# Rotary projections of q and k: two products a batch with even and odd members split over the tile, in place of four

## The chip, the cores and the metric

The kernel runs on one core of one Trainium2 chip. The metric is the device time of one execution in microseconds (us); less is better. The engines are TensorE (PE in the rows, PEld for its weight loads), VectorE (DVE), ScalarE (ACT), GpSimd (POOL) and SyncE (SP), which here only issues DMAs. Each runs its own list of instructions in order and waits for the others by semaphores.

## The reference, cut to what matters

Eight sequences of 512 rows with 128 features. The rows are normalized (`xn`), and then two branches are computed and joined: 16-head causal attention with a head size of 8, whose q and k are turned by a rotary embedding, and a mixture of 8 experts of which each row uses 2.

```python
KQV = jnp.einsum('bsd,ed->bse', X, W_KQV)
K, Q, V = jnp.split(KQV, [D, 2 * D], axis=-1)
def _rope(x, freqs):
    xr = x[..., ::2]
    xi = x[..., 1::2]
    yr = xr * cos - xi * sin
    yi = xr * sin + xi * cos
    return jnp.stack([yr, yi], axis=-1).reshape(x.shape)
scores = jnp.einsum('bhqd,bhkd->bhqk', Q, K) / sqrt(d)
...
x = x + s * g        # s: attention of xn, g: silu(xn + experts(xn))
```

Only the products of q with k enter the scores, so the order of the 8 members of a head doesn't matter as long as q and k share it.

## The kernel before

The whole order is written out by hand. `timeline()` (line 74) makes a table of stages i = -2 to 9 of 40 steps each, and every engine walks the same table and takes the events that are its own. In a stage i from 0 to 7 PE makes, at every step, one tile of key-by-query scores of batch i (L953), which ACT exponentiates (L600), and one tile of query-by-key scores of batch i + 1 (L982), of which DVE takes the row maxima (L795). Each of the two kinds has two PSUM banks in turn, so PE may be two tiles ahead of its reader. Between them the events of the step run: products of probabilities with v ("pv", L1020), expert tiles ("F", "H", "H2", "lift", "glu": 72 tiles over stages 1 to 5, 15 a stage) and the preparation of q and k of a batch that is two stages ahead.

That preparation is what the change touches. For batch b it lies in stage b - 2, at steps 11 to 14 (batches 0 and 1: stages -2 and -1, steps 1 to 4), as four events `Q(b, c)`. Each is one float32 product of a 128x128 weight with 512 columns (L1049) into one of three PSUM banks of a ring that nine kinds of events share, and one DVE product with a table (L850): c = 0 is q times cos, c = 1 is q with the members of each pair swapped times a sin table that carries the sign, c = 2 and 3 are the same for k. Then, by the helper `cut` (L345) and by ACT, in steps 15 to 21: `sum` (POOL adds the two halves, 128x1024, L349), `hi` (ACT rounds to bfloat16, L629), `rest` (POOL, L352), `mid` (ACT, L632) and `low` (POOL, L355). For batch 2 DVE does the three parts of POOL. The tile `parts` with three bfloat16 parts goes to DRAM at step 22 (L415, one DMA of 128 partitions, 786,432 bytes, in runs of 1 KB) and comes back as stacks of rows `qs` and `ks` at steps 25 and 39 (L431, nine DMAs for each half of the heads, rows of 8 KB on 24, 16 or 8 partitions).

SP waits for `low` before the store, and at step 25 for the landing of the store. Behind it in SP's list stand loads of expert rows (`xs`, L449, issued five steps ahead of the event F that transposes them on PE, L1085) and stores of expert results (L452). ACT has the copy of F's bank to `slot` (L668) behind `hi` in step 16, and PE's next expert product (L1092) waits for that copy. `scatter` events (L550, 64 indirect DMAs on POOL) begin in step 5 of stage -1, behind the `sum` of batch 1; the first expert tile of stage 1 waits for all 64. The first scores of stage -1 wait for `routed`, the end of a long chain of small DVE operations (`route`, L751 to L784) that follows the logits (L994), and these stand behind the products of batch 0 in PE's list.

Of the kernel before, what the change touches and what calls it, by code (L numbers as in the profile page):

```python
# [16 lines left out]
P = 128  # L17
# [6 lines left out]
NG = H // HG  # L24
HALF = H // 2
VC = 16
LIMIT, ALPHA, EPS, THETA = 7.0, 1.702, 1e-5, 10000.0
# [43 lines left out]
def timeline():  # L71
# [7 lines left out]
    def put(i, k, name, which):  # L79
        at[i + k // STEPS][k % STEPS].append((name, which))  # L80
# [4 lines left out]
    for b in range(B):  # L85
# [3 lines left out]
        if b >= 2:  # L89
            put(i, q0 - 3, "xq", b)  # L90
        for c in range(4):
            put(i, q0 + c, "Q", (b, c))
        for name, k in (("sum", 4), ("hi", 5), ("rest", 7), ("mid", 8), ("low", 10)):
# [106 lines left out]
def atleast(eng, sem, n):  # L200

    if n > 0:
        eng.wait_ge(sem, n)
# [3 lines left out]
def build(nc, x_h, wq_h, wv_h, wo_h, cos_h, sin_h, scale_h, gate_w_h, gate_b_h, w1_h, b1_h, w2_h, b2_h, out_h):  # L207
    ctx = ExitStack()
    with ctx:
        def sb(name, shape, dt=F32):  # L210
            return ctx.enter_context(nc.sbuf_tensor(name, shape, dt))
# [10 lines left out]
        b2 = weights[:, :, B2_AT:B1_AT].bitcast(BF16)  # L222
        wq, wv, wo = sb("wq", [P, 4 * P]), sb("wv", [P, D]), sb("wo", [P, D])
        cos, sin = sb("cos", [P, S]), sb("sin", [P, S])
# [7 lines left out]
        qk_sin = sb("qk_sin", [P, 2, S])  # L232
        parts = sb("parts", [P, 2, 3, S], BF16)
        xp = sb("xp", [P, S])
# [54 lines left out]
        def dram(name, shape, dt=F32):  # L289
            return nc.dram_tensor(name, shape, dt).ap()  # L290
# [4 lines left out]
        y_d = dram("y_d", (NF * P, D))  # L295
        parts_d = dram("parts_d", (2, 2, 3, DH, H * S), BF16)
        m_d = dram("m_d", (2, 3, HALF * S), BF16)
# [47 lines left out]
        def cut(engine, by, name, b):  # L345

            if name == "sum":
                by.wait_ge(roped, NTH["Q", (b, 3)])
                engine.tensor_tensor(qk[:, :, :], qk[:, :, :], qk_sin[:, :, :], ALU.add).then_inc(qk_sum, 1)  # L349
            elif name == "rest":  # L350
                by.wait_ge(hi_done, NTH["hi", b])
                engine.tensor_tensor(qk[:, :, :], qk[:, :, :], parts[:, :, 0, :], ALU.subtract).then_inc(rest_done, 1)  # L352
            elif name == "low":
                by.wait_ge(mid_done, NTH["mid", b])
                engine.tensor_tensor(parts[:, :, 2, :], qk[:, :, :], parts[:, :, 1, :], ALU.subtract).then_inc(low_done, 1)  # L355

# [4 lines left out]
        def _(sp):  # L361
# [24 lines left out]
            for i, k, events in steps():  # L386
                for name, a in events:
                    if name == "xv":

                        if a == 0:  # L390
                            sp.wait_ge(xnT_out, 16 * B)
                        sp.wait_ge(ready["Q"], NTH["Q", (min(a + 1, B - 1), 3)])
                        sp.dma_start(xp[:, :], xnT_d[:, a * S:(a + 1) * S]).then_inc(xv_in, 16)
# [16 lines left out]
                    elif name == "parts":  # L410
                        sp.wait_ge(low_done, NTH["low", a])

                        for half in range(2):
                            atleast(sp, stack_in[a % 2][half], STACK_LOADS * 16 * (a // 2))
                        sp.dma_start(parts_d[a % 2].rearrange("a c d (h q) -> (d h) (a c) q", h=H),  # L415
                                     parts[:, :, :, :].rearrange("p a c q -> p (a c) q")).then_inc(parts_out, 16)
                    elif name == "stack":
                        b, half = a
                        sp.wait_ge(parts_out, 16 * (b + 1))
                        if b < 2:  # L420
# [9 lines left out]
                        for t, row, qk_at, lo, n in loads:  # L430
                            sp.dma_start(t[b % 2][row:row + DH * n, h0:h0 + HALF, :],  # L431
                                         src[qk_at, lo:lo + n, :, h0 * S:(h0 + HALF) * S].rearrange("c d x -> (c d) x")
                                         ).then_inc(stack_in[b % 2][half], 16)
# [137 lines left out]
        def _(act):  # L571
# [30 lines left out]
            for i, k, events in steps():  # L602
                if 0 <= i < B:
                    exponentials(i, k)
                for name, a in events:
# [20 lines left out]
                    elif name == "hi":  # L626
                        act.wait_ge(qk_sum, NTH["sum", a])
                        atleast(act, parts_out, 16 * a)
                        nc.scalar.copy(parts[:, :, 0, :], qk[:, :, :]).then_inc(hi_done, 1)  # L629
                    elif name == "mid":  # L630
                        act.wait_ge(rest_done, NTH["rest", a])
                        nc.scalar.copy(parts[:, :, 1, :], qk[:, :, :]).then_inc(mid_done, 1)  # L632
                    elif name == "rowt":
# [46 lines left out]
        def _(dve):  # L680
# [118 lines left out]
            for i, k, events in steps():  # L799
                for name, a in events:  # L800
# [42 lines left out]
                    elif name == "Q":  # L843
                        b, c = a
                        dve.wait_ge(ready["Q"], NTH["Q", a])
                        if c == 0:

                            atleast(dve, low_done, b)
                        dst, tab = ((qk, cos), (qk_sin, sin))[c % 2]
                        v.tensor_tensor(dst[:, c // 2, :], ring_bank((name, a)), tab[:, :], ALU.mult).then_inc(roped, 1)  # L850
                    elif name == "H2":
# [264 lines left out]
def rope_tables():  # L1116

    inv = (1.0 / np.float32(THETA) ** (np.arange(0, DH, 2, dtype=np.float32) / np.float32(DH))).astype(np.float32)
    f = np.arange(S, dtype=np.float32)[None, :] * inv[:, None]
    cos, sin = np.cos(f.astype(np.float64)), np.sin(f.astype(np.float64))  # L1120
    cos = np.repeat(cos, 2, axis=0)
    sin = np.stack([-sin, sin], axis=1).reshape(DH, S)
    return tuple(np.ascontiguousarray(np.repeat(t, H, axis=0).astype(np.float32)) for t in (cos, sin))

# [30 lines left out]
```

## Time and profile before

| | us |
|---|---|
| median of 3 runs | 591.52 (587.86 to 595.41) |
| the profiled execution | 590.32 |
| its span, first to last instruction | 588.5 |
| mean granted TensorE clock | 0.925 of full speed |

The span is what the rows below count in; 1.8 us of the profiled execution lie outside of it. In a timeline row stand the start, the length, the engine, the line, what is written from what, and in brackets how long the engine had been idle and what ended that. Rows of PE with a count such as x2 are merged; a float32 product is recorded as two passes.

### The profile page before, as it was taken

The numbers are of one execution on the slowest core, as the hardware profiler recorded it, in microseconds if no ns is written. First come the engines' busy times: TensorE is split into PE (matmuls) and PEld (weight loads), VectorE is DVE, ScalarE is ACT, GpSimd is POOL, SyncE is SP. The second block draws the span as 40 slices with busy tenths as digits, with TensorE's granted clock in tenths as the row PEclk, the third lists the DMA queues.
The fourth block names the chain that finished last, engine by engine and source line by source line (L and its number), as shares of the span: only waits on it lengthen the run. The fifth ranks groups of instructions, "written<-read, shape, count | busy, mean of one in ns | idle before, by whom it ended". The sixth has DMA issues, their size and how long they took to land.

```text
span 588.5 us, 11831 instructions
## 1 busy us (share of the span) xinstructions
PE 472.5 (80%) x3638; PEld 300.8 (51%) x3690; DVE 481.4 (82%) x1775; ACT 353.0 (60%) x679; POOL 390.0 (66%) x511
## 2 busy tenths in 40 slices
PE   0390765977499999989999989989999987877874
PEld 0280211433275666666676666666676654333532
DVE  7938897788587989889897979889897986897563
ACT  0236010564475877686876867686876865555862
POOL 9341387777456967597666867597666867777750
PEclk9985755889799999999999999999999999998997
DMA  9957927316221334206321444206331435454562
GB/s 275 343 196 144 229 90 157 111 52 177 75 74 37 110 92 92 64 25 164 70 74 38 112 85 90 64 26 164 72 72 37 113 90 139 119 163 127 149 172 72
DMA packets 71817, 67.02 MB, mean 114 GB/s; under 512 B 9499, under 2 KB 63387, under 8 KB 69659
## 3 DMA queue, kind: packets, MB, share of 16 engines
q1 hardware_dynamic: 67659, 57.87, 37.4%
q0 software_dynamic: 4096, 8.40, 5.0%
q8 instruction: 30, 0.49, 0.4%
q14 instruction: 32, 0.26, 0.2%
HBM read 37.78 MB, written 28.45 MB: 113 GB/s over the span
## 4 chain that ended last, share of the span: by engine, by line
PE 30%; DVE 28%; POOL 18%; issue 12%; DMA 7%; SPq 2%; ACT 2%; ACTq 0%; DVEq 0%; POOLq 0%
POOL sorted_d L550 11%; DVE bank L795 9%; PE bank L1020 7%; DVE lin L861 4%; PE bank L982 4%; PE bank L1049 4%; PE bank L1092 3%; PE bank L953 3%; PE bank L1080 3%; DVE glu L857 2%; DMA xs<-sorted_d 2%; DVE rowmax L795 2%; DMA xall<-xn_d 2%; PE bank L1070 2%; PE bank L1028 2%
## 5 line engine op out<-in xcount | busy, mean ns | idle before, releaser
L795 DVE CUSTOM_DVE_ANT_0 bank<-bank,mask 128x512 f32<-128x512 f32 (+3 forms) x512 | 240.4, 515 | 41.3 <-PE bank L982 39.8
L600 ACT ACTIVATE probs<-bank 128x512 f32<-128x512 f32 x320 | 188.6, 603 | 96.5 <-PE bank L963 64.1
L982 PE MATMUL bank<-ks,qs 96*128 96x512 bf16 (+3 forms) x512 | 133.1, 323 | 43.6 <-DVE rowmax L795 28.4
L538 POOL TENSOR_SCALAR lin<-lin,xall 128x128 f32<-128x128 f32 x144 | 90.7, 640 | 82.2 <-DVE lin L861 82.2
L953 PE MATMUL bank<-qs,ks 128*128 128x384 bf16 (+3 forms) x460 | 104.3, 297 | 3.6 <-ACT probs L600 2.0
L982 PEld LDWEIGHTS bank<-ks,qs 96*128 96x128 bf16 x512 | 45.7, 102 | 95.9 <-DVE rowmax L795 61.2
L1020 PE MATMUL bank<-probs,vs 128*16 128x512 f32 (+3 forms) x1024 | 84.3, 449 | 2.0 <-ACT probs L600 0.7
L550 POOL DMA_INDIRECT sorted_d<-xall,index x64 | 62.8, 981 | 19.1 <-issue 19.1
L795 DVE DVE_READ_ACCUMULATOR2_ANT rowmax<- 128x1 f32 x512 | 73.0, 143 | 0.0
L661 ACT COPY xall<-weights 128x840 f32 x72 | 64.2, 892 | 7.6 <-DMA sorted_d<-xall,index 6.1
L953 PEld LDWEIGHTS bank<-qs,ks 128*128 128x128 bf16 x512 | 47.7, 99 | 35.0 <-issue 4.7
L522 POOL TENSOR_SCALAR_AFFINE_SELECT probs<-probs 128x384 f32<-128x384 f32 (+1 forms) x120 | 56.0, 498 | 9.5 <-ACT probs L600 9.5
L564 POOL DMA_INDIRECT xall<-y_d,index x48 | 47.6, 993 | 15.1 <-issue 14.2
L542 POOL TENSOR_TENSOR lin<-lin,glu 128x256 f32<-128x256 f32 x72 | 52.5, 730 | 6.0
L1092 PE MATMUL bank<-slot,xall 128*128 128x128 f32 x288 | 47.0, 286 | 9.5 <-issue 4.9
L861 DVE TENSOR_SCALAR lin<-bank,xall 128x128 f32<-128x128 f32 x144 | 52.0, 404 | 0.0
L668 ACT COPY slot<-bank 128x256 f32<-128x256 f32 (+1 forms) x75 | 27.6, 368 | 40.6 <-PE bank L1085 37.5
L1092 PEld LDWEIGHTS bank<-slot,xall 128*128 128x128 f32 x288 | 39.3, 190 | 21.4 <-issue 12.2
L1020 PEld LDWEIGHTS bank<-probs,vs 128*16 128x16 f32 x1024 | 23.8, 97 | 49.7 <-issue 44.7
L1080 PE MATMUL bank<-xall,lin 128*128 128x128 f32 x288 | 45.8, 282 | 0.7
L1028 PE MATMUL bank<-slot,xall 128*128 128x128 f32 x288 | 43.6, 274 | 0.8
L857 DVE TENSOR_SCALAR glu<-bank,xall 128x128 f32<-128x128 f32 x144 | 43.7, 346 | 0.0
(157 smaller groups left out, 718.3 us busy)
## 6 DMA issues: line engine op xcount, KB each, us to landing
parts_d<-parts SPq DMA_DIRECT2D x8, 768.0 KB
ks<-parts_d SPq DMA_DIRECT2D x96, 64.0 KB
sorted_d<-probs SPq DMA_DIRECT2D x4, 1152.0 KB, 8.6
xs<-sorted_d SPq DMA_DIRECT2D x72, 64.0 KB, 2.2
y_d<-slot SPq DMA_DIRECT2D x72, 64.0 KB, 1.5
xall<-in_x SPq DMA_DIRECT2D x16, 256.0 KB, 4.6
xp<-xnT_d SPq DMA_DIRECT2D x14, 256.0 KB, 4.7
qs<-parts_d SPq DMA_DIRECT2D x16, 192.0 KB
```

The lines of the kernel that those rows point to most:

```text
L522: nc.gpsimd.affine_select(out=blk, in_=blk, compare_op=ALU.is_ge, fill=0.0, base=0, pattern=[[0, blk.shape[1]], [1, P]], channel_multiplie ...
L538: nc.gpsimd.tensor_scalar(lin[:, a % HBUF, at], lin[:, a % HBUF, at], chosen[:, a % WBUF, LIN_B + c:LIN_B + c + 1], None, ALU.add).then_in ...
L550: nc.gpsimd.indirect_dma_start(out=sorted_d, out_offset=bass.IndirectOffsetOnAxis(ap=index[:, s, t:t + 1], axis=0), in_=xall[:, t, :], in_ ...
L600: nc.scalar.activation(dst, src, ACT.Exp, scale=float(DH) ** -0.5).then_inc(exp_done, 1)
L661: nc.scalar.copy(chosen[:, a % WBUF, :], src).then_inc(weights_chosen, 1)
L795: ins = v.tensor_tensor_reduce(out=scores, in0=scores, in1=mask[:, S - w:S], scale=1.0, scalar=LEAST, op0=ALU.add, op1=ALU.max, accum_out= ...
L861: ins = v.tensor_scalar(lin[:, a % HBUF, P * c:P * (c + 1)], src[:, I + P * c:I + P * (c + 1)], w[:, LIN_LO + c:LIN_LO + c + 1], w[:, LIN_ ...
L953: ins = nc.tensor.matmul(out[:, col:col + w], ks[par][:, h, P * kt:P * (kt + 1)], qs[par][:, h, P * kt:S], start=(n == 0 or not by_pe), st ...
L982: ins = nc.tensor.matmul(out[:, col:col + w], qs[par][0:MROW, h, P * qt:P * (qt + 1)], ks[par][0:MROW, h, 0:w], start=True, stop=True, ski ...
L1020: ins = nc.tensor.matmul(bank[32 * c:32 * c + VC, PV_BANK, P * kt:S], vs[:, kt, HG * g + c, :], probs[:, g % 2, c, PT_AT[kt]:PT_AT[kt] + w ...
L1080: nc.tensor.matmul(dst[:, Y_AT], hid[:, a % HBUF, P * c:P * (c + 1)], w[:, W2_AT + D * c:W2_AT + D * (c + 1)], start=(c == 0), stop=False)
L1092: nc.tensor.matmul(dst[:, P * c:P * (c + 1)], w[:, P * c:P * (c + 1)], slot[:, a % FBUF, X_AT], start=True, stop=True)
```

## The change

The weights `wq` shrink from four blocks of 128 columns to two. Block 0 holds the even members of q (64 columns) and of k (64 columns), block 1 the odd ones. One product thus gives partitions 0 to 63 the even (or odd) members of q and 64 to 127 those of k. There are two events `Q(b, c)` a batch, at steps 11 and 13 (1 and 3 for batches 0 and 1), and each now has two DVE operations: a product with cos, and a `scalar_tensor_tensor` with a factor of 1 or -1 and sin, written to the other half of `qk_sin`. The five operations of the cut keep their shapes. The tile `parts` is laid out part by part and even and odd inside, and since q and k now share the tile by partitions, its store is two DMAs of 64 partitions and 393,216 bytes each. The stacks are loaded as before, nine DMAs a half, from rows of the same length.

```diff
-        for c in range(4):
-            put(i, q0 + c, "Q", (b, c))
+        for c in range(2):
+            put(i, q0 + 2 * c, "Q", (b, c))
...
-        wq, wv, wo = sb("wq", [P, 4 * P]), sb("wv", [P, D]), sb("wo", [P, D])
+        wq, wv, wo = sb("wq", [P, 2 * P]), sb("wv", [P, D]), sb("wo", [P, D])
...
-        parts = sb("parts", [P, 2, 3, S], BF16)
+        parts = sb("parts", [P, 3, 2, S], BF16)
...
-        parts_d = dram("parts_d", (2, 2, 3, DH, H * S), BF16)
+        parts_d = dram("parts_d", (2, 2, 3, 2, DH // 2, H * S), BF16)
...
-                        sp.dma_start(parts_d[a % 2].rearrange("a c d (h q) -> (d h) (a c) q", h=H),
-                                     parts[:, :, :, :].rearrange("p a c q -> p (a c) q")).then_inc(parts_out, 16)
+                        for n in range(2):
+                            sp.dma_start(parts_d[a % 2, n].rearrange("c e i (h q) -> (i h) (c e) q", h=H),
+                                         parts[n * HALF_P:(n + 1) * HALF_P, :, :, :].rearrange("p c e q -> p (c e) q")
+                                         ).then_inc(parts_out, 16)
...
-                        sp.wait_ge(parts_out, 16 * (b + 1))
+                        sp.wait_ge(parts_out, 32 * (b + 1))
...
-                        dst, tab = ((qk, cos), (qk_sin, sin))[c % 2]
-                        v.tensor_tensor(dst[:, c // 2, :], ring_bank((name, a)), tab[:, :], ALU.mult).then_inc(roped, 1)
+                        src = ring_bank((name, a))
+                        v.tensor_tensor(qk[:, c, :], src, cos[:, :], ALU.mult)
+                        v.scalar_tensor_tensor(qk_sin[:, 1 - c, :], src, (1.0, -1.0)[c], sin[:, :], ALU.mult, ALU.mult
+                                               ).then_inc(roped, 1)
...
-    order = np.array([h * DH + d for d in range(DH) for h in range(H)])
-    swapped = np.array([h * DH + (d ^ 1) for d in range(DH) for h in range(H)])
+    even, odd = (np.array([h * DH + d for d in range(e, DH, 2) for h in range(H)]) for e in range(2))
-    wq = np.concatenate([wqm[order], wqm[swapped], wk[order], wk[swapped]], axis=0).T
+    wq = np.concatenate([wqm[even], wk[even], wqm[odd], wk[odd]], axis=0).T
```

## Rows read from the trace of the kernel before

**Rows 1.** The page: busy time by engine, and the chain that ended last.

```profile
PE 472.5 (80%) x3638; PEld 300.8 (51%) x3690; DVE 481.4 (82%) x1775; ACT 353.0 (60%) x679; POOL 390.0 (66%) x511
...
PE 30%; DVE 28%; POOL 18%; issue 12%; DMA 7%; SPq 2%; ACT 2%; ACTq 0%; DVEq 0%; POOLq 0%
```

**Rows 2.** Timeline of PE, stage 3: second and fourth product, the stall, F32.

```profile
310.40 1.12 PE L1049 MATMUL bank<-xp,wq 128*128 128x512 f32 x2
...
315.90 1.12 PE L1049 MATMUL bank<-xp,wq 128*128 128x512 f32 x2
316.87 0.38 PE L982 MATMUL bank<-ks,qs 96*128 96x256 bf16 x2
...
321.76 0.68 PE L1092 MATMUL bank<-slot,xall 128*128 128x128 f32 x4 [0.98 <-issue]
...
345.70 0.33 PE L1085 MATMUL bank<-ident,xs 128*128 128x128 f32 x1 [1.15 <-DMA xs<-sorted_d]
```

**Rows 3.** Timeline of DVE, stage 3: the two products with sin.

```profile
311.57 0.69 DVE L850 TENSOR_TENSOR qk_sin<-bank,sin 128x512 f32<-128x512 f32 x1 [1.79 <-PE bank L1049]
...
317.07 0.69 DVE L850 TENSOR_TENSOR qk_sin<-bank,sin 128x512 f32<-128x512 f32 x1 [1.55 <-PE bank L1049]
```

**Rows 4.** Groups by line and shape, DVE: an operation of the new form.

```profile
L904 DVE SCALAR_TENSOR_TENSOR xall<-xall 128x512 f32<-128x512 f32 x6 | 4.2, 694 | 5.3 <-ACT xall L676 5.3
```

**Rows 5.** Timeline of POOL, stage 3: expert work, sum, expert work, low.

```profile
314.24 1.18 POOL L538 TENSOR_SCALAR lin<-lin,xall 128x128 f32<-128x128 f32 x2 [3.97 <-DVE lin L861]
...
317.84 2.47 POOL L349 TENSOR_TENSOR qk<-qk,qk_sin 128x1024 f32<-128x1024 f32 x1 [0.30 <-DVE qk_sin L850]
320.73 1.28 POOL L538 TENSOR_SCALAR lin<-lin,xall 128x128 f32<-128x128 f32 x2 [0.41 <-DVE lin L861]
...
328.33 2.13 POOL L355 TENSOR_TENSOR parts<-qk,parts 128x1024 bf16<-128x1024 f32 x1
```

**Rows 6.** Timeline of ACT, stage 3: the cast hi and the copy behind it.

```profile
320.34 1.04 ACT L629 CAST parts<-qk 128x1024 bf16<-128x1024 f32 x1 [0.34 <-POOL qk L349]
321.30 0.37 ACT L668 COPY slot<-bank 128x256 f32<-128x256 f32 x1
```

**Rows 7.** The chain that ended last, stage 3 (start, length): first product, store, row load.

```profile
306.78 0.87 PE bank L1049 x2
...
330.49 3.71 DMA parts_d<-parts
...
338.24 7.42 DMA xs<-sorted_d
```

**Rows 8.** Timeline of PE: the same transpose F32 in stages 2 and 4.

```profile
279.11 0.33 PE L1085 MATMUL bank<-ident,xs 128*128 128x128 f32 x1 [0.43 <-DMA xs<-sorted_d]
...
411.15 0.33 PE L1085 MATMUL bank<-ident,xs 128*128 128x128 f32 x1
```

**Rows 9.** DMA view, windows 44.3 to 48 (in 40 slices) and 54 to 55.

```profile
GB/s 0 0 0 0 0 0 0 0 0 0 188 332 376 343 354 354 343 343 354 343 354 343 354 343 343 343 354 354 343 343 354 343 343 332 255 67 0 0 0 0
...
DMA packets 14, 0.06 MB, mean 57 GB/s; under 512 B 7, under 2 KB 7, under 8 KB 7
```

**Rows 10.** Timelines of PE, DVE and POOL before stage 0, and the last scatter.

```profile
30.99 3.60 PE L1049 MATMUL bank<-probs,wq 128*128 128x512 f32 x8
...
42.18 2.12 POOL L355 TENSOR_TENSOR parts<-qk,parts 128x1024 bf16<-128x1024 f32 x1 [1.15 <-ACT parts L632]
...
44.00 0.42 DVE L751 TENSOR_TENSOR glu<-bank,rr 128x256 f32<-128x256 f32 x1 [8.68 <-PE bank L994]
...
65.45 0.56 DVE L795 CUSTOM_DVE_ANT_0 bank<-bank,mask 128x384 f32<-128x384 f32 x1
...
66.17 0.69 DVE L850 TENSOR_TENSOR qk_sin<-bank,sin 128x512 f32<-128x512 f32 x1
...
66.94 2.34 POOL L349 TENSOR_TENSOR qk<-qk,qk_sin 128x1024 f32<-128x1024 f32 x1 [21.02 <-DVE qk_sin L850]
...
154.51 0.96 POOL L550 DMA_INDIRECT sorted_d<-xall,index  x1 [0.31 <-issue]
```

More of the change, by code:

```diff
@@ L25 @@
 HALF = H // 2
+HALF_P = P // 2
 VC = 16
@@ L347, in cut @@
             if name == "sum":
-                by.wait_ge(roped, NTH["Q", (b, 3)])
+                by.wait_ge(roped, NTH["Q", (b, 1)])
                 engine.tensor_tensor(qk[:, :, :], qk[:, :, :], qk_sin[:, :, :], ALU.add).then_inc(qk_sum, 1)
@@ L351, in cut @@
                 by.wait_ge(hi_done, NTH["hi", b])
-                engine.tensor_tensor(qk[:, :, :], qk[:, :, :], parts[:, :, 0, :], ALU.subtract).then_inc(rest_done, 1)
+                engine.tensor_tensor(qk[:, :, :], qk[:, :, :], parts[:, 0, :, :], ALU.subtract).then_inc(rest_done, 1)
             elif name == "low":
                 by.wait_ge(mid_done, NTH["mid", b])
-                engine.tensor_tensor(parts[:, :, 2, :], qk[:, :, :], parts[:, :, 1, :], ALU.subtract).then_inc(low_done, 1)
+                engine.tensor_tensor(parts[:, 2, :, :], qk[:, :, :], parts[:, 1, :, :], ALU.subtract).then_inc(low_done, 1)
         block = ctx.enter_context(nc.Block())
@@ L391, in _ @@
                             sp.wait_ge(xnT_out, 16 * B)
-                        sp.wait_ge(ready["Q"], NTH["Q", (min(a + 1, B - 1), 3)])
+                        sp.wait_ge(ready["Q"], NTH["Q", (min(a + 1, B - 1), 1)])
                         sp.dma_start(xp[:, :], xnT_d[:, a * S:(a + 1) * S]).then_inc(xv_in, 16)
@@ L431, in _ @@
                             sp.dma_start(t[b % 2][row:row + DH * n, h0:h0 + HALF, :],
-                                         src[qk_at, lo:lo + n, :, h0 * S:(h0 + HALF) * S].rearrange("c d x -> (c d) x")
+                                         src[qk_at, lo:lo + n, :, :, h0 * S:(h0 + HALF) * S].rearrange("c e i x -> (c e i) x")
                                          ).then_inc(stack_in[b % 2][half], 16)
@@ L627, in _ @@
                         act.wait_ge(qk_sum, NTH["sum", a])
-                        atleast(act, parts_out, 16 * a)
-                        nc.scalar.copy(parts[:, :, 0, :], qk[:, :, :]).then_inc(hi_done, 1)
+                        atleast(act, parts_out, 32 * a)
+                        nc.scalar.copy(parts[:, 0, :, :], qk[:, :, :]).then_inc(hi_done, 1)
                     elif name == "mid":
                         act.wait_ge(rest_done, NTH["rest", a])
-                        nc.scalar.copy(parts[:, :, 1, :], qk[:, :, :]).then_inc(mid_done, 1)
+                        nc.scalar.copy(parts[:, 1, :, :], qk[:, :, :]).then_inc(mid_done, 1)
                     elif name == "rowt":
@@ L1120, in rope_tables @@
     cos, sin = np.cos(f.astype(np.float64)), np.sin(f.astype(np.float64))
-    cos = np.repeat(cos, 2, axis=0)
-    sin = np.stack([-sin, sin], axis=1).reshape(DH, S)
-    return tuple(np.ascontiguousarray(np.repeat(t, H, axis=0).astype(np.float32)) for t in (cos, sin))
+    return tuple(np.ascontiguousarray(np.tile(np.repeat(t, H, axis=0), (2, 1)).astype(np.float32)) for t in (cos, sin))
 def kernel(L0_attn_X, L0_attn_W_KQV, L0_attn_W_O, L0_ffn_norm_scale, L0_ffn_gate_w, L0_ffn_gate_b,
```

## The prediction, made before the changed kernel was run

> **What bounds the kernel now.** I read the page first: PE is busy 80% of the span and DVE 82%, and the chain that ended last is spread over PE (30%), DVE (28%) and POOL (18%) [rows 1]. So no engine bounds the whole; each stretch has to be read for its last wait. I then took the chain in order of time and, for one stage, the timelines of every engine side by side. The reader is to see four stretches.
>
> First, up to about 155 us, POOL sets the pace. The sum of batch 1 waits 21.02 us for the last rope product of DVE, and from its start at 66.94 POOL runs its 64 scatters without a gap worth naming to 154.51 [rows 10]. What starts that chain earlier ends it earlier, and everything else of stage 0 is hidden beneath it, the products of batch 2 among it.
>
> Second, the Q steps of stages 1 to 5 (batches 3 to 7). All four products lie back to back with other work of PE; the pair to a product occupies PE 0.87 us, or 0.97 where the row at 315.90 is followed by the next one at 316.87 [rows 2]. DVE meanwhile stands idle 1.79 and 1.55 us for the second and the fourth product [rows 3]. PE bounds this stretch, and DVE has room.
>
> Third, two steps later, POOL and ACT take over: the sum starts at 317.84 and takes 2.47 us [rows 5], the cast waits for it, the slot copy stands behind the cast [rows 6], and PE's expert product waits 0.98 us for that copy [rows 2].
>
> Fourth, the store of the parts: POOL ends `low` at 330.46 [rows 5], the store takes 3.71 us, SP issues nine stack loads behind it, and the expert rows issued after those land 7.42 us later [rows 7]. PE waits 1.15 us for them in stage 3 [rows 2], 0.43 in stage 2, none in stage 4 [rows 8]. I call this transpose F32, after its step.
>
> **The change part by part.**
>
> PE loses the second and fourth product, 2 x 0.97 = 1.94 us a batch. DVE keeps four operations of 512 columns. Two become a scalar_tensor_tensor; one of that shape takes 694 ns [rows 4] against 0.69 us for a product of now [rows 3]. That row reads SBUF where the new one reads PSUM, as the row of 0.69 does, so I cost the change of form at nothing (at most 0.1 us on 16 operations). They now come in pairs. Behind a pair wait the row maxima of step 11, about 0.6 us later than now; PE needs them only two steps on, and DVE's idle 1.79 us [rows 3] covers that. Without the cover it would cost 0.6 us twice a batch, 1.2 us.
>
> What the 1.94 us become. I moved the timelines of stage 3. From step 12 on PE is 0.97 us early, so POOL's expert work of 314.24 starts at 313.27. POOL runs from there without its gap of 0.30 us, because the rope is now done before it asks, so the sum starts at 316.6 in place of 317.84: 1.24 us early [rows 5]. PE comes to its expert product about 2 us early, but the copy it needs stands behind the cast and the cast behind the sum [rows 6], so it is 1.24 us early there; its stall grows from 0.98 to some 1.7 us. POOL also loses its gap of 0.41 us before 320.73 [rows 5], so `low` ends 0.97 + 0.30 + 0.41 = 1.68 us early. Two bounds follow for a stage: PE and DVE gain 1.24 us, and the store is issued 1.68 us early.
>
> The store. It is two DMAs over 64 partitions each. The second issue (0.4 us) hides under the transfer of the first. The transfer itself moves the same bytes in the same runs of 1 KB; now it goes at about 345 GB/s, so 0.786 MB take 2.3 us of the 3.71 [rows 7, 9]. No row shows 64 partitions. The nearest are this one with 128 and, far off, the tail of stack loads on 8 partitions, 57 GB/s [rows 9]: few partitions do limit a transfer, but the rows don't show where that ends. Below, it stays at 345 GB/s, an addition d of 0 (a gain is excluded, the bytes and runs being the same). Above, the rate halves with the partitions, d = 2.3 us. I take the middle, 1.2 us, as neither end has a row nearer. What is late next is the stack, then SP's expert rows, then F32. The row loads come 1.68 - d early: 0.48 us.
>
> The Trainium skill bears on this place: SBUF — State Buffer, section "Door 1: The DMA port swizzle (why `[64,N]` ≈ `[32,N]`)", says that partitions 0 to 63 reach only 8 of the 16 ports that DMAs use, at about 27 GB/s a port, and its section "Can I just issue two DMAs to hit both halves?" says that two transfers in flight, one for each half, hardly gain on one. By it the store would be an estimated 0.786 / 0.218 = 3.6 us of transfer, d = 1.3 us. The 57 GB/s of the 8-partition loads agree with it (two ports, 54 GB/s).
>
> F32 then decides stages 1 to 4: PE would be 1.24 us early, the rows 0.48 us, in stages 2 and 3 PE waits for them already and in stages 1 and 4 I take the landing as just in time, so each gains 0.48. Four stages: 1.9 us. Stage 5 has no tile left to load at F32, so it keeps 1.24 us.
>
> Before stage 0. Eight passes on PE took 3.60 us, some 3.45 until the next work [rows 10]; half of them gone lets the logits end 1.7 us earlier. The routing chain could start at 42.3 in place of 44.00, but there it overlaps POOL's `low` of 42.18 to 44.30 [rows 10], with which DVE never overlapped before, and its first scores also need the stacks, whose store is now slower. Bounds: 0 (the stacks or POOL hold it) to 1.7; I take 1.0. Then batch 1: its ropes are complete one row-maximum step sooner, from 65.45 to 66.17 = 0.72 us, plus a wait of 0.16 before the second product; 0.9 us. POOL's chain starts 1.9 us early and so ends. Nothing in stage 0 is near it: PE and DVE are idle before its end. The smaller load of `wq` is hidden.
>
> Sum: 1.9 + 1.9 + 1.24 = 5.0 us. The profiled execution took 590.32 (span 588.5), so 585.3; it stands 1.2 us under the median of the runs, 591.52, which gives 586.5.
>
> **The rivals.** With d the lateness of the store and p the gain before stage 0 (0.9 to 2.6), the sum is 4 x (1.68 - d), but at most about 1.24 to 1.68 a stage, plus 1.24 + p.
>
> The forecast, d from 0.7 to 1.8: 584 to 590. Chance 0.60. (The estimate by the page's 3.6 us lies inside this case.)
>
> The store is not slowed (d under 0.7). Stages 1 and 4 are capped at 1.24, stages 2 and 3 gain 1.68; 5.8 + 1.24 + 1.9 = 9.0 us, 582.5. For it: the engines of the DMA may be the limit, and they stay 16. Chance 0.15.
>
> The store runs at half rate or a little worse (d 1.8 to 2.5): at 2.3, stages 1 to 4 lose 0.62 each, 2.5 us, and 1.24 + 1.9 remain above that: 590.9, in effect no change. The two products are then gone from PE and the time is not. Chance 0.13.
>
> The full 1.94 us arrive in all five stages: PE's stall doesn't grow, as POOL keeps up, and the rows land in time. 9.7 + 1.9 = 11.6 us, 579.9. Against it: POOL is occupied from 314.24 on with gaps of only 0.30 and 0.41 us [rows 5]. Chance 0.05.
>
> Slower: the store is later than 2.5 us, which is where the four losses eat up all that is gained. If both halves go one after the other with a full latency each, the second adds a whole 3.71 [rows 7] less the common part; at d = 3.7 the stages lose 8.1 us, the rest gives 3.1: 596.5. Against it: SP issues both without a wait between, so that the latencies should overlap. Chance 0.07.
>
> **How the numbers follow.** The predicted time is the forecast's, 586.5. The range takes in the first three cases, 0.88: from 582.0 to 591.5. What can be told from no change here is about 2%, 11.8 us. Faster by more needs nearly every term at its best, the fourth case: 0.04. Slower by more needs d of over 5 us: 0.03. The rest, 0.93, is within 2%.
>
> **What would show it.** In the profile after: 32 fewer passes in L1049's group and 16 rope products of each form near 0.69 us; DVE's waits for L1049 down from 1.79 and 1.55 us to almost nothing; the sum starting 9.8 us after the first product of its stage, where it is 317.84 - 306.78 = 11.06 now [rows 5, 7]; PE's stall before L1092 near 1.7 us; the store near 4.9 us from issue to the first stack load in place of 3.73; F32 waiting on DMA in stages 1 to 4, near 0.8 us longer than now; the last scatter near 152.6. The forecast is wrong if the store takes its old time, if F32 never waits, or if the sum does not move.

## The result and the profile after

| | before | after |
|---|---|---|
| median of 20 runs each, us | 593.51 (587.86 to 597.05) | 592.06 (585.60 to 598.83) |
| ratio after / before, 95% interval | | 0.9933 [0.9904, 0.9961] |
| the profiled execution, us | 590.32 | 586.44 |
| its span, us | 588.5 | 584.6 |
| mean granted TensorE clock | 0.925 | 0.927 |

The ratio is worth 4.0 us on the 593.5 of before (2.3 to 5.7). The ratio and its interval leave out the executions that were over 1.5% above the fastest of their kernel (7 of 20 after, 1 of 20 before), while the medians above are of all 20 and stand only 1.45 us apart, so the 4.0 us lean on that choice. The forecast was 5.0 us, so by the ratio the number held. The working behind it did not hold everywhere, and the profile shows where. First the page of the changed kernel: busy time, the chain that ended last, and the issue of the store.

```profile
PE 457.5 (78%) x3606; PEld 291.8 (50%) x3658; DVE 485.6 (83%) x1775; ACT 353.9 (61%) x679; POOL 392.9 (67%) x511
...
PE 27%; DVE 25%; POOL 20%; issue 12%; DMA 10%; SPq 2%; ACT 2%; ACTq 0%; DVEq 0%; POOLq 0%
...
parts_d<-parts SPq DMA_DIRECT2D x16, 384.0 KB, 4.3
```

PE lost 32 passes (3638 to 3606) and 15 us of busy time. In the chain PE went from 30% to 27% and DMA from 7% to 10% [rows 1]. That is the study in one line: the time that PE no longer spends on products goes in part into waiting for a DMA. Timeline of PE, one row for the first scores of stage -1, then for each of the stages 1 to 5 the first product (L1054) and the transpose F32 (L1090):

```profile
60.88 0.61 PE L987 MATMUL bank<-ks,qs 96*128 96x512 bf16 x1 [10.56 <-DMA ks<-parts_d]
...
177.22 1.02 PE L1054 MATMUL bank<-xp,wq 128*128 128x512 f32 x2
...
215.57 0.33 PE L1090 MATMUL bank<-ident,xs 128*128 128x128 f32 x1 [1.57 <-DMA xs<-sorted_d]
...
243.08 1.03 PE L1054 MATMUL bank<-xp,wq 128*128 128x512 f32 x2
...
282.15 0.33 PE L1090 MATMUL bank<-ident,xs 128*128 128x128 f32 x1 [2.29 <-DMA xs<-sorted_d]
...
309.64 1.04 PE L1054 MATMUL bank<-xp,wq 128*128 128x512 f32 x2
...
314.87 1.02 PE L1054 MATMUL bank<-xp,wq 128*128 128x512 f32 x2
...
323.67 0.68 PE L1097 MATMUL bank<-slot,xall 128*128 128x128 f32 x4 [1.68 <-issue]
...
347.24 0.33 PE L1090 MATMUL bank<-ident,xs 128*128 128x128 f32 x1 [0.82 <-DMA xs<-sorted_d]
...
374.74 1.03 PE L1054 MATMUL bank<-xp,wq 128*128 128x512 f32 x2
...
412.56 0.33 PE L1090 MATMUL bank<-ident,xs 128*128 128x128 f32 x1 [1.04 <-DMA xs<-sorted_d]
...
440.13 1.03 PE L1054 MATMUL bank<-xp,wq 128*128 128x512 f32 x2
```

F32 now waits in all four stages, where it waited in two [rows 2, 8], and the stall before the expert product is 1.68 us where it was 0.98 [rows 2]. Timeline of POOL: `low` and `sum` of the first batches, the last scatter, the sum of stage 3, the first gather.

```profile
41.77 2.12 POOL L356 TENSOR_TENSOR parts<-qk,parts 128x1024 bf16<-128x1024 f32 x1 [1.15 <-ACT parts L635]
...
67.18 2.34 POOL L350 TENSOR_TENSOR qk<-qk,qk_sin 128x1024 f32<-128x1024 f32 x1 [21.67 <-DVE qk_sin L854]
...
155.51 0.96 POOL L553 DMA_INDIRECT sorted_d<-xall,index  x1 [0.30 <-issue]
...
319.87 2.35 POOL L350 TENSOR_TENSOR qk<-qk,qk_sin 128x1024 f32<-128x1024 f32 x1
...
485.53 1.07 POOL L567 DMA_INDIRECT xall<-y_d,index  x1 [0.16 <-issue]
```

The sum of stage 3 starts 319.87 - 309.64 = 10.23 us after the first product (11.06 before by [rows 5, 7], or 11.23 by the start in PE's timeline, 306.61). But the sum of batch 1 and the last scatter are later than before, by 0.24 and 1.00 us [rows 10], not 1.9 earlier. Timeline of SP (the store of the parts, L417, and the stack loads, L434), batch 0 and stage 3:

```profile
43.92 1.29 SPq L417 DMA_DIRECT2D parts_d<-parts  x2
49.18 1.10 SPq L434 DMA_DIRECT2D qs<-parts_d  x3
...
332.17 1.25 SPq L417 DMA_DIRECT2D parts_d<-parts  x2
...
337.64 1.33 SPq L434 DMA_DIRECT2D qs<-parts_d  x3
```

From the issue of the store to the first stack load: 5.26 us for batch 0 (before 44.33 to 48.05, 3.72) and 5.47 in stage 3 (before 3.73). The DMA view of the first of these, 43.9 to 49.2 us in 40 slices, busy tenths and rate:

```profile
DMA  0000000001699998998999889999999996641000
GB/s 0 0 0 0 0 0 0 0 0 46 170 240 216 201 216 201 224 224 185 216 232 170 147 162 224 302 301 294 294 286 255 270 247 186 209 155 62 0 0 0
```

The first half of the bytes moves mostly at 170 to 240 GB/s where 128 partitions moved at 345 [rows 9], the second half faster, at up to 302; the transfer fills 27 slices of 0.1325 us, 3.6 us. By the estimate from the Trainium skill's page SBUF — State Buffer, section "Door 1: The DMA port swizzle", it was to take 3.6 us, at 218 GB/s. The trace agrees on the total and on the mean rate (0.786 MB in 3.6 us), but not on the rate of the second half, which is above 218. Last, DVE: the routing chain's second operation and its end, and the products with sin in stage 3.

```profile
41.36 0.42 DVE L754 TENSOR_TENSOR glu<-bank,rr 128x256 f32<-128x256 f32 x1 [6.45 <-PE bank L999]
41.82 2.35 DVE L755 TENSOR_TENSOR glu<-glu,gate_b 128x256 f32<-128x256 f32 x1
...
58.62 0.18 DVE L787 TENSOR_SCALAR expert<-o_sb 1x72 int32<-1x72 f32 x1
...
311.60 0.68 DVE L854 SCALAR_TENSOR_TENSOR qk_sin<-bank,sin 128x512 f32<-128x512 f32 x1
...
316.83 0.68 DVE L854 SCALAR_TENSOR_TENSOR qk_sin<-bank,sin 128x512 f32<-128x512 f32 x1
```

The waits of DVE for its products are gone [rows 3] and the new form takes 0.68 us. The routing starts 2.64 us earlier than before (41.36 against 44.00), then one operation of 0.42 us takes 2.35: it ends at 44.17, just behind the end of POOL's `low` (41.77 to 43.89).

All of this, in one table. "Q" is the first product of a stage, "F" the F32 of the same stage; times in us from the timelines.

| | before | after | after, again (e1) | e9 | e10 |
|---|---|---|---|---|---|
| first scores, stage -1 | 59.68 | 60.88 | 60.52 | 59.98 | 59.38 |
| last scatter | 154.51 | 155.51 | 154.38 | 153.93 | 155.03 |
| Q of stage 1 | 175.43 | 177.22 | 176.09 | 175.10 | 176.05 |
| Q to F, stage 1 | 37.81 | 38.35 | 37.82 | 36.62 | 37.76 |
| Q to F, stage 2 | 38.36 | 39.07 | 38.46 | 36.62 | 37.77 |
| Q to F, stage 3 | 39.09 | 37.60 | 39.57 | 36.61 | 37.77 |
| Q to F, stage 4 | 37.95 | 37.82 | 38.89 | 37.19 | 37.77 |
| first gather | 485.18 | 485.53 | 489.34 | 477.90 | 484.88 |
| gather to the end | 103.3 | 99.1 | 101.8 | 100.7 | 104.8 |

Up to the first gather the changed kernel is 0.35 us *behind*. The 3.9 us by which its profiled execution is shorter all lie after it, in work that the change doesn't touch: before, the granted clock was 0.71 and 0.66 of full speed from 525 to 530 and from 540 to 545 us, after it was 1.00 in both stretches. One pair of profiles therefore doesn't explain the ratio, and the experiments had to.

### The profile page after: what moved, and what is told of

The parts are those of the page before. It is cut to its first block, busy times and chain, and to the rows that moved or that the text cites. A ratio compares the mean times of both kernels' runs of the same rounds, so it can differ in the third digit from the quotient of the medians.

```text
span 584.6 us, 11759 instructions
## 1 busy us (share of the span) xinstructions
PE 457.5 (78%) x3606; PEld 291.8 (50%) x3658; DVE 485.6 (83%) x1775; ACT 353.9 (61%) x679; POOL 392.9 (67%) x511
## 4 chain that ended last, share of the span: by engine, by line
PE 27%; DVE 25%; POOL 20%; issue 12%; DMA 10%; SPq 2%; ACT 2%; ACTq 0%; DVEq 0%; POOLq 0%
POOL sorted_d L553 11%; DVE bank L798 8%; PE bank L1025 7%; PE bank L987 4%; DMA xs<-sorted_d 4%; DVE lin L866 4%; PE bank L1097 4%; PE bank L958 3%; PE bank L1085 2%; DMA xall<-xn_d 2%; DVE glu L862 2%; DVE rowmax L798 2%; DMA parts_d<-parts 2%; PE bank L1033 2%; POOL qk L350 2%
## 5 line engine op out<-in xcount | busy, mean ns | idle before, releaser
L671 ACT COPY slot<-bank 128x256 f32<-128x256 f32 (+1 forms) x75 | 27.6, 367 | 44.3 <-PE bank L1090 41.1
```

## The experiments

All ratios are to the kernel before, on the same chip, with 95% intervals.

### e1: the changed kernel once more

No edit. Is the length after the first gather chance?

> The changed kernel once more, unaltered. Theory A: what the change does by the start of stage 6 adds up to nothing (the first gather starts at 485.5 us of the span against 485.2 before), and the 3.9 us by which its profiled span is shorter arose in stages 6 and 7, which the change doesn't touch, from stretches at the lower granted clock that fell differently. Then the first gather starts at 485 to 486 again, while the length from there to the end of the span is free to differ from the 99.1 us of the first profile by some microseconds (103.3 before). Rival B: the change itself shortens the end; then that length is 99 us again, within 0.5.

Measured: 592.86 us, ratio 0.9926 [0.9881, 0.9971], span 591.1, first gather 489.34. The length after the gather did differ with the code unchanged (101.8 against 99.1). But the gather didn't stay where theory A had put it: it came 3.8 us later. Up to the first product of stage 3 this execution was 2.3 us ahead of the first; then it lost 3.5 us in stage 3 and 2.6 in stage 4. The row load of stage 3 shows why. Chain that ended last (start, length), first of the first profile, then of this one:

```profile
342.00 5.20 DMA xs<-sorted_d
```

```profile
339.73 7.14 DMA xs<-sorted_d
```

The same load of rows, behind the same stack loads, took 5.20 us to land in one execution and 7.14 in the other. What follows such a wait, in PE's timeline and by windows (start:end, length, busy time of PE, PEld, DVE, ACT, POOL, granted clock, DMA share, GB/s):

```profile
346.92 0.33 PE L1090 MATMUL bank<-ident,xs 128*128 128x128 f32 x1 [2.78 <-DMA xs<-sorted_d]
...
375.98 1.04 PE L1054 MATMUL bank<-xp,wq 128*128 128x512 f32 x2
```

```profile
346.90:348.90 2.00, 1.99 (x12) 0.93 (x16) 1.40 (x6) 1.54 (x4) 0.00 (x0) 0.66 0.15 43
348.90:350.90 2.00, 2.00 (x17) 0.50 (x9) 0.13 (x2) 1.01 (x2) 0.92 (x2) 0.50 0.00 0
```

Behind the idle 2.78 us the granted clock is 0.66 and then 0.50 of full speed, that is 1.2 GHz, and F32 to the next Q takes 29.06 us in place of 27.50 (347.24 to 374.74 in the first profile). The two windows of 2 us alone lose an estimated 0.7 and 1.0 us of full clock, which covers the difference. So a long wait can be paid again: here 1.6 us more.

### e2: the kernel before with its store split

```diff
-                        sp.dma_start(parts_d[a % 2].rearrange(...), parts[:, :, :, :]...).then_inc(parts_out, 16)
+                        for n in range(2):
+                            sp.dma_start(parts_d[a % 2][:, :, 4 * n:4 * n + 4, :].rearrange(...),
+                                         parts[64 * n:64 * n + 64, :, :, :]...).then_inc(parts_out, 16)
```

> The kernel before with one edit: the store of the parts is two DMAs of 64 partitions in place of one of 128. Theory A: the split alone makes the store 1.8 us later, so that F32 waits some 1.8 us more in stages 1 to 4 and the first scores of stage -1 wait for their stacks; the first gather starts about 4 x 1.8 + 1 = 8 us later, at 493, and the kernel is some 8 us slower (ratio 1.014). Rival B: the split costs nothing, as the bytes and the 16 DMA engines are the same; first gather at 485, ratio 1.000.

Measured: 604.58 us, ratio 1.0195 [1.0146, 1.0243]; first gather 496.95, 11.8 us later. Timeline of SP, stage 3:

```profile
337.89 1.25 SPq L416 DMA_DIRECT2D parts_d<-parts  x2
...
343.45 1.06 SPq L432 DMA_DIRECT2D qs<-parts_d  x3
```

5.56 us from store to stack, as in the changed kernel. F32 waits 1.66, 2.04, 2.00 and 1.96 us; Q to F sums to 159.35 us over stages 1 to 4 where it was 153.21, so 6.1 us are the loads being late. In three of the four stages F32 to the next Q took 29.1 us in place of 27.5 (4.8 us together), with the granted clock at 0.50 to 0.54 in a window of 2 us behind each of these waits; the last 0.8 us lie ahead of stage 1. The split alone costs 2%, more than the 1.4% that it was put at, as the waits that it makes also cost clock.

### e3: the changed kernel with one store

The weight columns are ordered by member, then q or k, then head, so that the partitions fit one DMA of 128.

```diff
-        parts_d = dram("parts_d", (2, 2, 3, 2, DH // 2, H * S), BF16)
+        parts_d = dram("parts_d", (2, 3, 2, DH // 2, 2, H * S), BF16)
...
-                        for n in range(2):
-                            sp.dma_start(parts_d[a % 2, n].rearrange("c e i (h q) -> (i h) (c e) q", h=H), ...
+                        sp.dma_start(parts_d[a % 2].rearrange("c e i n (h q) -> (i n h) (c e) q", h=H), ...
```

> The changed kernel with the store made whole again: the 128 columns of a weight block are ordered by member, then q or k, then head, so that one DMA of 128 partitions stores the tile and the stacks can still be loaded in rows as before. Everything else is as in the changed kernel, two products a batch. Theory A: the store takes 3.7 us up to the first stack load again, F32 waits no more than before, each of stages 1 to 5 gains the 1.1 us that the earlier slot copy gives and the prologue gains 0.7 (the blocked operation of the routing stays): first gather near 485.2 - 5.5 - 0.7 = 479, ratio to before 0.989. Rival B (the split costs nothing): no better than the changed kernel, first gather at 485.5.

Measured: 582.92 us, ratio 0.9820 [0.9781, 0.9859]; first gather 477.53. The gain is about two and a half times that of the change as made, and more than the 0.989 that was expected. Timeline of PE, then of SP in stage 3:

```profile
58.95 0.59 PE L985 MATMUL bank<-ks,qs 96*128 96x512 bf16 x1 [8.64 <-DVE expert L785]
...
276.49 0.33 PE L1088 MATMUL bank<-ident,xs 128*128 128x128 f32 x1 [0.71 <-DMA xs<-sorted_d]
```

```profile
326.52 0.37 SPq L416 DMA_DIRECT2D parts_d<-parts  x1
...
330.24 2.15 SPq L432 DMA_DIRECT2D qs<-parts_d  x3
```

3.72 us from store to stack, as before. The first scores wait for the routing again (DVE), not for the stacks, and stand 0.7 us earlier than before; the last scatter is at 153.12, 1.4 us earlier. F32 waits 0.40 and 0.71 us and then not at all. So the split costs 1.1% of the changed kernel, 6.3 us by the ratios (0.9926 - 0.9820), and it is both the F32 waits and the late first scores.

### e4: the changed kernel, each product made twice

```diff
-                        ins = nc.tensor.matmul(dst, wq[:, P * c:P * (c + 1)], src, start=True, stop=True)
+                        nc.tensor.matmul(dst, wq[:, P * c:P * (c + 1)], src, start=True, stop=True)
+                        ins = nc.tensor.matmul(dst, wq[:, P * c:P * (c + 1)], src, start=True, stop=True)
```

> The changed kernel with each product made twice into the same bank, so that PE has the four products a batch of before and all else (paired rope operations, split store) is as changed. Theory A: in stages 1 to 5 PE's loss of 1.74 us a batch comes back, so that the paired ropes and the split store stand alone: each of the five stages is 0.5 to 1.1 us longer than in the changed kernel, first gather 3 to 5 us later than 485.5, ratio to before 1.007. Rival B: the removed products were hidden, because F32 waits for rows anyway: first gather within 0.5 us of 485.5.

Measured: 600.87 us, ratio 1.0133 [1.0089, 1.0177]; first gather 493.06. Giving PE its old load back costs 2.1% (1.0133 - 0.9926), 12 us by the ratios, where 1.4% was expected. The gather comes 7.5 us later than in the first profile of the changed kernel (3 to 5 were expected) and 3.7 later than in e1. The sign is thus shown, the size is not settled by a profile. PE's stall before the expert product falls back to 0.98 us, as [rows 2] had it: this stall only takes up what PE gains beyond the sum.

### e5: e3 with the cut of batch 0 on DVE

```diff
-CUT_BY_DVE = (2,)
+CUT_BY_DVE = (0, 2)
...
-    put(-2, 6, "route", 0)
+    put(-2, 12, "route", 0)
```

> The changed kernel with one store of 128 partitions, and in addition DVE, not POOL, makes sum, rest and low of batch 0 (the routing chain stands behind them in DVE's list). Theory A, the prologue's loss: in the changed kernel the first big operation of the routing chain ran beside POOL's low and took 2.3 us in place of 0.42, so with low on DVE it takes about 0.4 again, the first scores of stage -1 stand 1.5 to 2 us earlier than 58.95, and the last scatter 1 to 2 us earlier than 153.12; ratio to the kernel before about 0.979. Rival B: that operation is long for another reason (what it reads comes late), it stays at about 2.3 us, the first scores stay at 59 or come later, since DVE now carries 3.4 us more ahead of the routing; ratio 0.982 or more.

Measured: 583.41 us, ratio 0.9836 [0.9782, 0.9890]. Timeline of DVE:

```profile
14.18 7.00 DVE L700 TENSOR_SCALAR va<-mv 128x32 f32<-128x32 f32 x1
...
45.14 0.42 DVE L753 TENSOR_TENSOR glu<-glu,gate_b 128x256 f32<-128x256 f32 x1
```

With no POOL work beside it the operation L753 takes 0.42 us (2.30 in e3), so what lengthened it was `low`. In the Trainium skill, SBUF — State Buffer, section "Who interferes with whom", says that a DVE instruction with two SBUF inputs and a GpSimd instruction that reads SBUF exclude each other, the later one waiting for the whole of the other. By that rule the trace agrees: in the changed kernel L755 reads `glu` and `gate_b` from SBUF and ends 0.28 us after `low`. L754, which has one input in PSUM, takes 0.42 us.

The first scores weren't earlier, though (60.35 against 58.95), so on the time rival B was right, and for reasons that neither theory had. The first reason is the other row, L700: this operation on 32 columns ends at 21.18, in e3 at 19.83 (5.97 us). Timeline of POOL in e5:

```profile
20.62 0.52 POOL L531 MEMSET weights<- 128x512 f32 x1
```

POOL fills tiles back to back here, in e3 until 19.80 and then it waits for its sum; without that sum in its list it goes on filling until 21.4, and DVE's operation on 32 columns ends where a fill ends: the one above (21.14) in e5, the last long one (19.80) in e3. That is read from the ends of the rows, not tried by itself; in all five kernels without that sum (e5 to e8 and e12) the products start at 32.34, in all others at 30.98 or 30.99. Everything behind it, the products among it (32.34 against 30.99), is 1.35 us late. Second, the logits take 10.59 us against 8.66: the granted clock fell sooner (from 35 to 38 us it was 0.90, in e3 1.00; from 38 to 41 it was 0.50 and 0.53).

### e6: e5 with the cut of batch 1 on DVE too

```diff
-CUT_BY_DVE = (0, 2)
+CUT_BY_DVE = (0, 1, 2)
```

> As the one before, with batch 1's sum, rest and low on DVE too, so that POOL, which makes the 64 scatters one behind the other, is 6.6 us less busy ahead of them. Theory A, POOL's list sets when the first expert tile can start: last scatter 5 to 7 us earlier than 153.12 and the first expert tile as much, with the gain at the end cut to 3 or 4 us by the scores of stage 0; ratio about 0.974. Rival B: scores and row maxima of stages -1 and 0 set the time, DVE's 3.4 us more are paid in full: ratio 0.982 or more though the last scatter moves.

Measured: 577.54 us, ratio 0.9721 [0.9662, 0.9779]; first gather 471.90. Timeline of POOL:

```profile
144.38 0.95 POOL L551 DMA_INDIRECT sorted_d<-xall,index  x1 [0.30 <-issue]
```

The last scatter is 8.7 us earlier than in e3, and 5.6 of them arrive at the gather. POOL's list did set this stretch, as [rows 10] said.

### e7: the kernel before with the edits of e5 and e6

```diff
-CUT_BY_DVE = (2,)
+CUT_BY_DVE = (0, 1, 2)
...
-    put(-2, 6, "route", 0)
+    put(-2, 12, "route", 0)
```

> The kernel before with the sums, rests and lows of batches 0 and 1 on DVE. It tells whether the gain of the last two runs comes from the cut alone. Theory A: its gain adds to that of the halved products, so the ratio is about 0.99 (batch 1: 0.992, batch 0: little, since in the kernel before the routing's operation already took 0.42 us). Rival B, no gain without the shorter products: 0.998 or more.

Measured: 590.02 us, ratio 0.9927 [0.9886, 0.9968]; last scatter 143.51. It adds to the rest: 0.9927 x 0.9820 = 0.975, and e6 has 0.972.

### e8: the changed kernel with the cut of batch 0 on DVE

The edits of e5 on the changed kernel.

> The changed kernel (two stores of 64 partitions) with batch 0's sum, rest and low on DVE. Theory A: the routing's first big operation takes 0.4 us, and the stacks of batch 0 land some 3 us earlier, so that the first scores of stage -1 don't wait for them: they start at 57 to 58.5 in place of 60.5 to 60.9, and the ratio falls from 0.993 to about 0.989. Rival B: the routing is as late as before and the first scores stay at 60 or more; ratio 0.993.

Measured: 596.10 us, ratio 0.9983 [0.9933, 1.0032], which is neither theory's, though the interval just takes in rival B's 0.993. The stacks came in time (first scores 59.65, released by DVE), and Q of stage 1 stands 0.8 us ahead of the changed kernel's. Then the row loads were late in each stage; F32 waited 2.45, 2.17, 2.75 and 1.41 us. PE's timeline, the third of these and the Q behind it:

```profile
352.30 0.47 PE L1090 MATMUL bank<-ident,xs 128*128 128x128 f32 x1 [2.75 <-DMA xs<-sorted_d]
...
381.34 1.03 PE L1054 MATMUL bank<-xp,wq 128*128 128x512 f32 x2
```

29.04 us in place of 27.50, and the same behind the first two. The code of these stages is that of the changed kernel. Why its loads landed in 7.0, 6.2, 7.3 and 5.5 us, when those of the changed kernel took 6.2, 6.1, 5.2 and 5.4 in its first profile and 5.4, 5.9, 7.1 and 6.3 in e1, no run tells.

### e9 and e10: the stack loads three steps later

If the store costs anything in stages 1 to 4 only because SP waits for it ahead of the row loads, then the wait can be moved behind them. e9 is the changed kernel with this edit, e10 the kernel before with it.

```diff
-        put(i, 25 if b != 0 else q0 + 12, "stack", (b, 0))
+        put(i, 28 if b > 1 else 25 if b == 1 else q0 + 12, "stack", (b, 0))
```

> The changed kernel, still with two stores of 64 partitions, but with the first stack loads of batches 2 to 7 at step 28 in place of 25, so that SP doesn't wait for the store ahead of the row loads. Theory A: the split store costs time in stages 1 to 4 only through the loads that stand behind it in SP's list. Then no F of step 32 waits over 0.5 us, the first Q of a stage stands about 36.6 us ahead of that F in stages 1 to 4 (in the changed kernel 38.35, 39.07, 37.60 and 37.82, together 6.4 us more), the first gather comes 6 us earlier, near 479, and the ratio to the kernel before is about 0.981, though the store is as slow as before the edit. Rival B: the store's 1.8 us, or the stacks that are now issued 3 steps later, hold up something else (the first scores of the next stage): ratio 0.988 or more.

> The kernel before with the same move of the stack loads. Theory A: it only loses the waits of F in step 32 that it has (0.43 and 1.15 us in the profiled execution), so the first gather comes about 2 us earlier and the ratio is 0.995 to 0.998. Rival B: the move helps by itself as much as in the changed kernel: 0.988 or less.

Measured: e9 584.58 us, 0.9881 [0.9849, 0.9913], first gather 477.90; e10 591.72 us, 0.9959 [0.9923, 0.9995], first gather 484.88. Timeline of PE, stage 1, of e9 and then of e10:

```profile
175.10 1.02 PE L1054 MATMUL bank<-xp,wq 128*128 128x512 f32 x2
...
211.72 0.28 PE L1090 MATMUL bank<-ident,xs 128*128 128x128 f32 x1
```

```profile
176.05 1.02 PE L1049 MATMUL bank<-xp,wq 128*128 128x512 f32 x2
...
213.81 0.28 PE L1085 MATMUL bank<-ident,xs 128*128 128x128 f32 x1
```

36.62 us against 37.76, and no wait in either. The table above has the other stages: 36.6 in three of e9's four (the fourth has 37.19, with a wait of 0.49 us for DVE in it) and 37.77 throughout e10. This is the cleanest reading of the study: where no load is late, halving the products is worth 37.77 - 36.62 = 1.15 us a stage. The store itself was no faster; timeline of SP in e9, stage 3:

```profile
326.13 1.25 SPq L417 DMA_DIRECT2D parts_d<-parts  x2
...
330.52 0.32 SPq L452 DMA_DIRECT2D xs<-sorted_d  x1
330.88 2.14 SPq L455 DMA_DIRECT2D y_d<-slot  x2
333.07 0.44 SPq L452 DMA_DIRECT2D xs<-sorted_d  x1
333.61 1.09 SPq L434 DMA_DIRECT2D qs<-parts_d  x3
```

A load of rows now goes out at 333.07, ahead of the stacks. Theory A holds for the waits and the gather (479 expected). On the ratio e9's 0.9881 stands at rival B's bound of 0.988: it gained 0.5% on the changed kernel where 1.2% was expected, with intervals that overlap (0.9881 to 0.9971 for e1). By the medians of all runs it gained 1.2% (584.58 on 592.36, against 592.86 on 593.72), so the size is not settled. e10 had its 0.4% but not its two microseconds at the gather (0.3): its last scatter was 0.5 us later, and a wait of 0.98 us came up before the F behind F32 in stage 2.

### e11: e9 with one store

The edits of e3 and e9 together.

> The changed kernel with one store of 128 partitions and the stack loads at step 28. Theory A: with nothing waiting behind the store, one store or two makes no difference in stages 1 to 4. What is left of the split is the prologue, where the first scores wait for the stacks (58.95 against 60.5 to 60.9 us): this kernel is 1 to 2 us ahead of the changed kernel with the same move, ratio about 0.979. Rival B: the split costs as much as it did without the move, and this kernel is 5 us or more ahead.

Measured: 583.45 us, ratio 0.9841 [0.9811, 0.9872]; first scores 58.95, first gather 478.39, 0.5 us later than in e9, as the F behind F32 waited 0.97, 0.16 and 0.90 us for its rows in three stages. One store or two now differ by 0.4%, 2.4 us by the ratios (intervals overlap), where it was 1.1% with the loads behind the store. That fits A better than B's 5 us, but isn't clear of the noise. The ratio of 0.979 wasn't reached: once the store is whole, moving the stacks gives nothing (e3 has 0.9820).

### e12: e6 with the stacks later

> The fastest kernel so far (one store, sums, rests and lows of batches 0 and 1 on DVE: ratio 0.972) with the stack loads at step 28. Theory A: it has only one wait of F left, 0.28 us, so next to nothing is won: 0.970 to 0.972. Rival B: the moved loads free more than the waits show: 0.968 or less.

Measured: 574.79 us, ratio 0.9697 [0.9662, 0.9731], A's value, and the fastest version: halved products, one store, the first two cuts on DVE, the stack loads at step 28. From e6 it can't be told apart.

## Why the prediction was right or wrong

**The total** was near: 5.0 us forecast, 4.0 measured by the ratio, 1.45 by the medians. 592.06 us lies just over the range's 591.5; the median of before in the same comparison was 593.51 and not the 591.52 that the forecast was scaled to, and 0.9933 x 591.52 is 587.6, inside. The likeliest case, that the split store takes back part of what the products give, is what happened. Two of its three terms missed, and the profile doesn't show 4 us where the working had put them: that the sum came out near is in good part luck.

**PE loses 1.94 us, of which 1.24 arrive.** Right, mis-sized by 8%: 1.15 us a stage (e9 against e10, and the fifth stage, Q to gather, 46.53 to 45.40 us). The stall of PE that takes the rest was to be about 1.7 and is 1.68. The rival "full 1.94 us" is out: even with no wait on a DMA left, e9 has 1.15.

**The change of form costs nothing.** Right: 0.68 us an operation. DVE's waits went, and the 0.6 us by which the row maxima come later wasn't to be seen in the stage length.

**The store is late by d = 1.2.** The mechanism was right, the size too small. From issue to first stack load the four stages have 5.57, 5.60, 5.47 and 5.83 us against 3.74, 4.31, 3.73 and 3.72: d is 1.3 to 2.1, mean 1.7, on the border between the forecast's case and the rival at half rate. The transfer alone grew by 1.3 us (2.3 to 3.6). What the forecast left out is the start. The first of the two issues occupies SP for 0.58 to 0.63 us where the one for 128 partitions took 0.37, and the first bytes move 1.2 us after the issue in place of 0.9 (batch 0: 45.1 on 43.92, against 45.2 on 44.33 by [rows 9]). The second issue did hide under the transfer. The 57 GB/s that the forecast took for the rate of a load on 8 partitions was weak evidence: in that microsecond the DMA engines were busy only 43% of the time, and the ones before and behind it had 98 and 66 GB/s. Also `low` came 1.35 us early (store issued 22.53 us after Q in stage 3, before 23.88), not 1.68. 1.35 - 1.7 is a loss of 0.4 us for the row loads, not a gain of 0.48.

**F32 decides stages 1 to 4, 0.48 us each.** F32 decides, but the sum of 1.9 us isn't there. Q to F in these stages is 153.21 us before, 152.84 in the first profile of after and 154.74 in the second: 0.4 gained or 1.5 lost. The step that failed is "I take the landing as just in time" with one landing time for all: the same load takes 5.2 to 7.4 us to land from one execution and stage to another, and PE waits for the late ones. Against the unhindered 36.62 us a stage the changed kernel loses 6.4 and 8.3 us in its two profiles; the kernel before loses 2.1 against its 37.77. Beyond that, the forecast had no price for what a long wait does afterwards: behind 9 of the 12 F32 waits of 1.6 us and more in all these profiles (e1, e2, e4 and e8) the next stretch took 1.5 to 1.6 us longer. The granted clock fell to 0.50 to 0.56 in a window of 2 us behind each of the nine and stayed at 1.00 behind the other three. Behind none of the shorter waits was the stretch that much longer.

**Before stage 0, 1.9 us earlier.** Wrong in sign for the change as made: the last scatter is 1.0 us later (0.1 earlier in e1), and Q of stage 1 1.8 and 0.7 later. Both halves of the bound that stood in the text came true together. The routing came to its first operation 2.64 us earlier and lost 1.93 to POOL's `low`, so its end is only 0.7 us earlier (58.80 against 59.52); then the first scores waited on for the stacks until 60.88, because the store was slow here too. I had put 1.0 between 0 and 1.7 without adding d to the stacks' own time. They land 10.8 to 11.7 us after their first issue (49.18 to 60.88 here, 49.17 to 59.98 in e9). From 48.05, where they were issued before, that is 58.9 to 59.7, level with the routing's 59.52; so nearly all of what the store lost showed. With one store (e3) the term is +0.7 at the first scores and +1.4 at the last scatter, close to what was forecast. The other part of the term, 0.9 us for batch 1, did arrive: from the first scores to the sum of batch 1 it was 6.30 us after and 7.26 before. What was mis-sized is the 1.0 of the first scores, which measured -1.2.

**Stage 5, 1.24 us:** right, 1.13.

**The "slower" rival** was put at d over 2.5 us. It didn't come, but e2 shows that its mechanism weighs more than its price: in the kernel before, d of 1.7 us made 11.6 us by the ratio, not the 4 x 1.7 = 6.8 us that its price a stage gives, as each late load costs its wait and, often, when the wait is long, the clock after it.

What stays open is how the 4.0 us of the ratio are spread. By the first profiles, the gather is 0.35 us late and the tail 4.2 shorter; by e1, 4.2 late and 1.5 shorter. The profiled execution of before was 3.2 us quicker than its median of 593.51, and no second profile of it was taken, so where its usual execution loses these is not shown. That halving the products is a gain and the split a loss is shown by the ratios (e2, e3, e4), clear of their intervals; the size of either in the changed kernel is not.

## What to carry to other kernels

A tile that is laid out anew for the sake of an engine should keep its store one DMA over all 128 partitions. Here the order of the weight's columns was free, and choosing it by member, then q or k, turned a gain of 0.7% into one of 1.8%. Before costing a slower transfer, list what stands behind the wait for it in the same queue: moving that wait three steps took the waits for late rows out of the stages without making the store any faster. And where a stage is decided by when a load lands, take a spread of landings from several stages, not one, and count what a wait does to the clock after it.

## What the runs showed of the hardware

- A store from 64 partitions moved mostly at 170 to 240 GB/s, where 128 partitions moved at 345; the second half of the bytes ran at up to 302. Together 3.6 us for 0.786 MB in place of 2.3.
- A DVE operation with both inputs in SBUF waits while POOL's tensor-tensor operation runs: 0.42 us alone, 2.35 and 2.30 when begun with `low`, 1.15 when the logits came later (e1, begun at 43.02).
- A DVE operation on 32 columns (L700) took 5.97 us in e3 and 7.00 in e5, in each case to the end of one of POOL's fills. With POOL's sum out of its list DVE was thus 1.35 us later, 15 us ahead of where the sum had stood; that one causes the other is read from the ends of the rows.
- The logits, the same 64 products, took from 8.44 us (e7) to 11.14 (e9): the granted clock fell to 0.50 of full speed in the middle of them, at a different place in each execution (from 35 to 38 us it was 1.00 in e7 and 0.58 in e9), though PE was busy throughout.
- After F32 had waited 2.78 us for a load, PE ran at 0.50 of full speed with hardly a gap; after 2.29 us in another execution it stayed at 1.00. The wait makes the fall likely, not certain.
